# A graph-attention and expert kernel: a new table of slots for the attention phase, scattered rows in a ring of five quads, and x transposed loaded at once

**Profiler page.** How to read it: one execution, slowest core, us unless ns; L and a number is a source line. 1 busy time by engine, 2 the same in 40 slices (tenths; PEclk the granted TensorE clock), 3 DMA queues, 4 the chain that set the end, 5 groups by cost and what they waited for, 6 DMA issues and landing times. The chain is left out here.

```text
span 1933.9 us, 30799 instructions
## 1 busy us (share of the span) xinstructions
PE 1728.6 (89%) x8828; PEld 1419.5 (73%) x8829; DVE 1499.6 (78%) x3364; ACT 1304.4 (67%) x2142; POOL 839.7 (43%) x577
## 2 busy tenths in 40 slices
PE   3899998999999999999999963499999999999995
PEld 3677777776776777777777752388888888888884
DVE  4978788888789788788888854377777877787873
ACT  2458577577577676676676663278787878888784
POOL 0000042352153054054234434257667676767675
PEclk9999999999999999999999985699999999999997
DMA  7632322523434244144222252457566666666564
GB/s 265 215 128 71 120 93 83 164 96 103 130 100 146 83 132 137 64 139 143 79 97 77 88 161 88 175 91 130 98 120 104 112 115 106 119 100 122 99 101 49
DMA packets 156874, 224.56 MB, mean 116 GB/s; under 512 B 14448, under 2 KB 131824, under 8 KB 156784
## 3 DMA queue, kind: packets, MB, share of 16 engines
q1 hardware_dynamic: 103936, 151.85, 24.9%
q0 software_dynamic: 52848, 71.61, 20.7%
HBM read 131.53 MB, written 91.87 MB: 116 GB/s over the span
## 5 line engine op out<-in xcount | busy, mean ns | idle before, releaser
L543 PE MATMUL acc<-arena 128*128 128x512 f32 x3072 | 796.1, 410 | 85.9 <-DVE arena L843 85.4
L543 PEld LDWEIGHTS acc<-arena 128*128 128x128 f32 x3072 | 576.0, 192 | 251.0 <-DVE arena L843 107.1
L1356 POOL DMA_INDIRECT out<-bytes,token x280 | 460.5, 1645 | 228.9 <-DVE bytes L1521 132.1
L496 POOL DMA_INDIRECT lists<-xrow,pos x256 | 362.2, 1415 | 426.9 <-DVE logits L957 163.9
L678 ACT ACTIVATE arena<-q,faint 128x1024 fp32r<-128x1024 f32 x256 | 293.3, 1146 | 145.5 <-DVE q L836 145.2
L843 DVE SCALAR_TENSOR_TENSOR arena<-q,faint,arena 128x1024 fp32r<-128x1024 f32 x256 | 325.7, 1272 | 0.0
L836 DVE SCALAR_TENSOR_TENSOR q<-r_row,bent,bytes 128x1024 f32<-128x1024 f32 x256 | 324.9, 1269 | 0.0
L1507 DVE TENSOR_TENSOR a_lo<-relu,a_hi 128x512 fp32r<-128x512 f32 x280 | 194.0, 693 | 102.4 <-ACT a_hi L1439 92.1
L1437 ACT ACTIVATE relu<-ps_a,bias 128x512 f32<-128x512 f32 x280 | 193.1, 690 | 63.6 <-DVE bias L1474 38.8
L1439 ACT ACTIVATE a_hi<-ps_a,bias 128x512 fp32r<-128x512 f32 x280 | 191.5, 684 | 0.0
L1402 PE MATMUL ps_y<-arena,a_hi 128*128 x1120 | 185.2, 287 | 0.0
(11 more groups left out here) (172 smaller groups left out, 2461.2 us busy)
## 6 DMA issues: line engine op xcount, KB each, us to landing
bytes<-lists SPq DMA_DIRECT2D x70, 520.0 KB, 4.9
xbuf<-x SPq DMA_DIRECT2D x56, 512.0 KB, 3.9
xres<-x SPq DMA_DIRECT2D x32, 512.0 KB, 5.3
xrow<-adjT SPq DMA_DIRECT2D x32, 512.0 KB, 4.8
out<-xres SPq DMA_DIRECT2D x32, 512.0 KB, 3.0
xT_tok<-xT SPq DMA_DIRECT2D x56, 256.0 KB, 3.6
r_row<-row_terms SPq DMA_DIRECT2D x16, 512.0 KB, 4.5
bytes<-L_ffn_expert_w SPq DMA_DIRECT2D x18, 256.0 KB, 6.3
```

What stands on the lines that cost most here:

```text
L496: pool.indirect_dma_start(A["lists"], bass.IndirectOffsetOnAxis(ap=pos[:, g % 2, u, k:k + 1].bitcast(U32), axis=0), xrow[:, g % 2, u, :], ...
L543: done = pe.matmul(acc[a][:, :], gs[:, s, cols], ps[:, n % PRING, ins], start=(s == 0 and i == 0), stop=(s == SLOTS - 1 and i == 2), skip_ ...
L1356: pool.indirect_dma_start(A["out"], bass.IndirectOffsetOnAxis(ap=token[:, s, h, u:u + 1].bitcast(U32), axis=0), y[:, s, h, u, :], None, bo ...
```

**Old kernel.**

- time, median of 3 runs (lowest to highest): 1932.93 us (1930.34 to 1935.77)
- time of the profiled execution: 1935.57 us
- span in its trace: 1933.9 us
- TensorE matmul busy: 1728.6 us (89%)
- TensorE weight load busy (overlaps the matmuls): 1419.5 us (73%)
- VectorE busy: 1499.6 us (78%)
- ScalarE busy: 1304.4 us (67%)
- GpSimd busy: 839.7 us (43%)
- mean granted TensorE clock: 0.958 of full speed

**Reference program.**

```python
def gnn(x, adj, W, a):                      # x: (8, 2048, 256), layer-normalised
    h = x @ W
    s1, s2 = h @ a[:256, 0], h @ a[256:, 0]
    e = leaky_relu(s1[:, :, None] + s2[:, None, :], 0.2)
    att = softmax(where(adj > 0, e, -9e15), axis=-1)
    return elu(att @ h)

def ffn(x, ...):                            # six experts, two for each token
    logits = softmax(relu(x @ router_w1 + router_b1) @ router_w2 + router_b2)
    top_w, top_i = top_k(logits, 2)
    weights = softmax(top_w)
    # each expert: three layers 256 -> 256 -> 256 -> 256 with bias, relu after the first two
    return sum(weights * chosen_expert_outputs)

x = x + gnn(layernorm(x), adj, W, a)
x = x + ffn(layernorm(x), ...)
```

**Modification.** The slot numbers of all engines are written anew, so that an instruction on one engine mostly stands three slots or more behind the one on another engine that it waits for. The projection takes a tile in every second slot instead of four slots in a row. The scattered rows, before two buffers of eight tiles, become five of four tiles, each with a semaphore of its own; the columns of the rows are written in two instructions, one for each quad. The ring q has three buffers instead of four. The semaphore that counted all routing steps is split in two (`picked`, `route`). In the prologue both halves of x transposed of the first graph are loaded without waiting, four conversions of the adjacency matrix instead of eight stand ahead of the first step (four more stand ahead in both), and the vector `a` and the columns of W go to other memory. The core of the diff:

```diff
-QRING = 4
+QRING = 3
+XRING = 5
-        xrow = sb("xrow", [P, 2, HT, ROW], F32)
+        xrow = sb("xrow", [P, XRING, QUAD, ROW], F32)
-        w = sb("w_cols", [P, KF, PW], F32)
+        w = q[:, QRING - 1, 0:KF * PW].rearrange("p (k f) -> p k f", k=KF)
-        arow = U[:, 0, 0:2 * FEAT].rearrange("p (s f) -> p s f", s=2)
+        arow = xTr[:, 1, 0:2 * FEAT].rearrange("p (s f) -> p s f", s=2)
-        EARLY = 8
+        EARLY = 4
...
+        def rows_scattered(n):
+            return (n // XRING + 1) * 16 * QUAD * TOPK
...
 sync, prologue:
+            sp.dma_start(xT0[:, :, :], A["xT_half"][0]).then_inc(xT0_in, 16)
             load_residual(0)
             sp.dma_start(xT1, A["xT_half"][1]).then_inc(xT1_in, 16)
             load_residual(1)
-            sp.wait_ge(wa_ready, 4)
-            sp.dma_start(xT0[:, :, :], A["xT_half"][0]).then_inc(xT0_in, 16)
...
 tensor, slots:
-                    if s in (0, 8) and exists(G - 2):
-                        router_hidden(G - 2, s // 8)
-                    if s % 8 in (1, 2, 3, 4) and exists(G - 1):
-                        project(G - 1, s // 8 * QUAD + s % 8 - 1)
-                    if s == 2 and exists(G - 3):
-                        count_ranks(G - 3)
-                    if s in (3, 11) and exists(G - 2):
-                        router_logits(G - 2, s // 8)
-                    if 9 <= s <= 12 and G % 2 == 0 and bn is not None:
...
+                    if s % 2 == 0 and exists(G - 1):
+                        project(G - 1, s // 2)
+                    if s == 3 and exists(G - 2):
+                        turn_rows(G - 2, 0)
+                    if s == 5 and exists(G - 2):
+                        router_hidden(G - 2, 0)
+                    if 6 <= s <= 9 and G % 2 == 0 and bn is not None:
...
+                    if s == 8 and exists(G - 3):
+                        count_ranks(G - 3)
+                    if s == 8 and exists(G - 2):
+                        router_logits(G - 2, 0)
+                    if s == 0 and exists(G - 3):
+                        router_logits(G - 3, 1)
+                    if s == 11 and exists(G - 2):
+                        turn_rows(G - 2, 1)
+                    if s == 13 and exists(G - 2):
+                        router_hidden(G - 2, 1)
...
 scalar, slots:
-                    if s == 0:
-                        if exists(G - 1):
-                            take_out(G - 1)
-                        if exists(G - 2):
-                            copy_turned(G - 2, 0)
-                        if exists(G - 3):
-                            act.activation(exout[:, :, :], exin[:, :, :], ACT.Exp).then_inc(exout_ready, 1)
-                    if s % 8 in (3, 4, 5, 6) and exists(G - 1):
-                        exp_parts(G - 1, s // 8 * QUAD + s % 8 - 3)
...
+                    if s in (0, 2) and exists(G - 2):
+                        exp_parts(G - 2, 6 + s // 2)
+                    if s == 1 and exists(G - 1):
+                        take_out(G - 1)
+                    if s % 2 == 0 and s >= 4 and exists(G - 1):
+                        exp_parts(G - 1, s // 2 - 2)
+                    if s in (5, 13) and exists(G - 2):
+                        copy_turned(G - 2, s // 8)
+                    if s == 7 and exists(G - 3):
+                        act.activation(exout[:, :, :], exin[:, :, :], ACT.Exp).then_inc(exout_ready, 1)
...
 vector, slots:
-                    if s == 1 and exists(G - 3):
-                        sum_up(G - 3)
-                    if s == 4 and exists(G - 3):
-                        ranks(G - 3)
-                    if s == 5 and exists(G - 2):
-                        add_bias(G - 2, 0)
-                    if s == 13 and exists(G - 2):
-                        add_bias(G - 2, 1)
-                    if s == 14 and even:
-                        score_copy(bn)
-                    if s % 8 in (3, 4, 5, 6) and exists(G - 1):
-                        reciprocal(G - 1, s // 8 * QUAD + s % 8 - 3)
...
+                    if s in (0, 2) and exists(G - 2):
+                        reciprocal(G - 2, 6 + s // 2)
+                    if s % 2 == 0 and s >= 4 and exists(G - 1):
+                        reciprocal(G - 1, s // 2 - 2)
+                    if s == 3 and exists(G - 3):
+                        add_bias(G - 3, 1)
+                    if s == 9 and exists(G - 3):
+                        sum_up(G - 3)
+                    if s == 11 and even:
+                        score_copy(bn)
+                    if s == 11 and exists(G - 3):
+                        ranks(G - 3)
+                    if s == 11 and exists(G - 2):
+                        add_bias(G - 2, 0)
+                    if s == 12 and exists(G - 3):
+                        positions(G - 3)
...
+                    if s == 14 and exists(G - 3):
+                        weight_gap(G - 3)
```

More of the change, by code:

```diff
@@ L285, in attend_stage @@
         rank_ready = sem("rank_ready")
-        scattered = [sem(f"scattered{i}") for i in range(2)]
+        scattered = [sem(f"scattered{i}") for i in range(XRING)]
         raw_in = [sem(f"raw_in{i}") for i in range(RAWS)]
@@ L300, in attend_stage @@
         COLS = C_ROW
[L301 to L304, removed]
+        P_LOGITS, P_BEST, P_INDEX = 1, 1 + QUAD, 1 + 2 * QUAD
+        PICKS = P_INDEX
+        (R_DIF, R_DIFE, R_IDXF, R_CHOSEN, R_SEL, R_SUM, R_RSUM, R_PDIF, R_RANK, R_BASE, R_PLACE, R_POSF, R_POS) = range(1, 14)
+        R_TOK, R_ONE, R_W1, R_W2, R_DW = 17, 18, 19, 21, 23
+        ROUTES = R_DW
         ENDING = HALVES + 3
         FILL = EXPERTS * LAYERS
-        MOMENTS = {4: (0,), 5: (1,), 6: (2,), 7: (3,), 8: (4,), 9: (5, 6), 10: (7,), 11: (8, 9), 12: (10, 11),
-                   13: (12, 13), 14: (14, 15)}
+        MOMENTS = {5: (0,), 6: (1,), 7: (2, 3), 8: (4, 5), 9: (6, 7), 10: (8,), 12: (9,), 13: (10,), 14: (11, 12),
+                   15: (13, 14, 15)}
         SCALE_AT = {(1, 8): 0, (1, 12): 1, (1, 15): 2, (0, 4): 3}
@@ L380, in _ @@
             load_rows(0, 0)
-            load_rows(0, 1)
             for p in range(STAGES, STAGES + EARLY):
                 load_adj(p)
+            load_rows(0, 1)
             for G in range(ENDING):
                 b, bn = G // 2, arriving(G)
+                even, odd = bn is not None and G % 2 == 0, bn is not None and G % 2 == 1
                 for s in range(SLOTS):
@@ L407, in _ @@
-                    if s == 1:
-                        if exists(G - 2):
[L409 to L413, removed]
+                    if s == 0 and G == HALVES:
+                        sp.wait_ge(q_ready, STEPS)
+                        for n in range(RAWS):
+                            load_weight(n)
@@ new lines, in _ @@
+                    if s == 0 and G % 2 == 0 and 0 < G < HALVES:
+                        load_rows(b, 1)
+                    if s == 0 and even:
+                        for c in range(2):
+                            at_least(sp, s_ready, (bn - 1) * (BT // 2) + 7 + c)
+                            load_xT(bn, c)
+                    if s == 0 and odd:
+                        sp.wait_ge(stat_ready, bn * BT + 16)
+                        load_x(bn, 1)
+                    if s == 2 and even:
+                        sp.wait_ge(glo_ready, b * 4 + 3)
+                        load_x(bn, 0)
@@ L414, in _ @@
+                    if s == 3 and exists(G - 2):
+                        store(G - 2, 1)
+                    if s == 6 and even:
                         sp.wait_ge(glo_ready, b * 4 + 4)
                         load_x(bn, 1)
[L416 to L427, removed]
@@ L428, in _ @@
-                    if s == 9:
-                        if exists(G - 1):
-                            store(G - 1, 0)
-                    if s == 10 and bn is not None and G % 2 == 0:
+                    if 7 <= s <= 9 and even:
+                        for c in range(2 * (s - 6), 2 * (s - 6) + 2):
+                            sp.wait_ge(s_ready, bn * (BT // 2) + c - 1)
+                            load_xT(bn, c)
+                    if s == 7 and even:
+                        sp.wait_ge(stat_ready, bn * BT + 4)
+                        load_x(bn, 2)
@@ L432, in _ @@
+                    if s == 9 and exists(G) and G >= 2:
+                        sp.wait_ge(xn_ready, (G - 2) * 2 + 2)
+                        for h in range(2):
+                            sp.wait_ge(x1_saved[G % 2][h], G // 2 * 16)
+                        load_residual(G)
+                    if s == 9 and even:
                         sp.wait_ge(stat_ready, bn * BT + 8)
                         load_x(bn, 3)
-                    if s == 10 and bn is not None and G % 2 == 1:
+                    if s == 10 and odd:
@@ L435, in _ @@
                         sp.wait_ge(glo_ready, bn * 4 + 1)
                         load_x(bn, 2)
[L437 to L441, removed]
+                    if s == 11 and odd:
+                        save_rows(bn)
+                        load_rows(bn, 0)
@@ L442, in _ @@
```

(183 more changed lines are left out.)

132 lines of the change are left out of this document (33 added, 99 removed).

**Predicted.** TensorE was taken to set the attention phase's pace, starved by VectorE's waits. 1932.9 less 50 (idle), 10 (stretching) and 5 (prologue), plus 10 (tail), gave 1878 us, range 1848 to 1912.

**After the run.** Faster: a run takes 1.4% less time than it did.

The changed kernel takes 1905.44 us (median of 4 runs, 1899.09 to 1908.55) against 1931.63 us of the kernel before in the same session: a ratio of 0.9859, 95% interval 0.9827 to 0.9891, so 26 us or 1.4% faster. The profiled execution took 1899.09 us (span 1897.4 us), 6 us under the median and with a mean granted TensorE clock of 0.964 against 0.960 in the other three; that of the kernel before lies 4 us over the median given here. So the two traces show some 10 us more gain than the medians, 36.5 us.

The account below looks back on a forecast made before the run.

Parts of the forecast that it names:

- what bounds the phase: In the attention phase TensorE sets the pace but is starved, 85.4 us of idle standing behind VectorE's low part of the weights.
- the prologue: Before the first step, a wait and four conversions are lost, about 5 us off.
- the tail: After the last step, a longer chain of slots with nothing to hide it gives about 10 us back.
- the steps: In the 256 attention steps, about 50 us of idle time and about 10 us of matmul stretching go.
- the 85.4 us that TensorE stood still behind the low part: TensorE's idle time before attention matmuls, behind VectorE's low part of the weights; about 50 us of it go.
- the stretching of the matmuls: In TensorE's 796.1 us busy, 52 us are stretching and overlapping ends, some hidden starvation; about 10 us go.
- the four consumers: VectorE's reads of logits, denominators, raw scores, exponentials get three or four slots' distance; most of their 136 us waits go.
- The strongest rival: Theory B in the experiments: VectorE's waits only show it ahead, TensorE is at its limit; time stays above 1895 us.
- The prediction's own way to the other side: Waits only move, ScalarE's copies stall the steps, later scatters lengthen the tail 20 us: 1945 us; chance of slower 0.09.

**Why the prediction was right in direction and too high in size.**

**The main cause of the outcome.** VectorE works in program order and makes the operands of every attention step, so a small result that it reads too early holds the steps. The change moved the reading of three such results (denominators, logits, exponentials) away from their producers; their waits fell from 102.5 us to about 1 us, and with these three put back to their old distances alone the kernel took 1919.2 us instead of 1905.4 us, so they carry, net, about 14 of the 26 us gained. The gain is small because three other waits of the same kind stayed or were made new: 55.5 us for the raw scores, 25.4 us for the peak, 21.3 us before the ranks. With these three taken away (the peak taken earlier in GpSimd's queue, the scores read two slots later, the row terms turned one slot earlier) the kernel took 1840.0 us, 65 us less than the changed kernel.

**Right: what bounds the phase.** The prediction said that TensorE sets the pace and starves because VectorE waits. In the run without the three waits TensorE was busy for 970.6 of the 975.9 us of the steps, where the kernel before needed 1076.2 us and the changed one 1038.3 us.

**Right: prologue and tail.** The forecast put 5 us on the prologue, for a wait and four conversions less; the first step starts 5.9 us earlier (43.72 instead of 49.63 us). The traces put it on the conversions: without four of them, each of which had stood behind a load, the stretch from VectorE's first split of the features to its first weights took 1.6 instead of 8.7 us. (In VectorE's order five conversions stand ahead of the first step instead of nine; there are no four more in both.) The earlier loads of x transposed show no gain: VectorE reads the first scores at 27.8 instead of 26.6 us. No run took these two apart. The forecast gave 10 us back in the tail, for the longer chain of slots; from the last step to the expert phase it is 117.3 instead of 108.6 us, and with the denominators, logits and exponentials put back to their old distances 109.2 us, so that these distances are the cause.

**Too high: the steps.** The forecast took 60 us off the steps. The trace of the fastest run shows 37.9 us, and by the medians it is about 28 us (26.2 us, less 5.9 of the prologue and 1.4 of the expert phase, plus the 8.7 us of the tail). One term of the sum was misread: of the 85.4 us that TensorE stood still behind the low part, 20.1 us lie before the first step, in the prologue, so that only 65.3 us were there to gain in the steps. The forecast took 50 us of them; they fell to 48.4 us, by 17 us. Of the stretching of the matmuls, where it took 10 us, 16 us went (796.1 to 779.7 us), in a trace with a high clock. The step that failed is the sentence that the new table puts each of the four consumers, the raw scores among them, three or four slots behind its producer. That holds for denominators (four) and logits (three); the exponentials got two slots instead of one, and their wait went all the same. It does not hold for the raw scores: TensorE's last scores stand in slot 9 and VectorE's copy in slot 11, two slots as before (12 and 14). Their wait grew from 33.3 to 55.5 us, because a VectorE that is no longer held earlier reaches this one sooner: with the three other results read at their old distances again, this wait is 17.2 us. The same result could have been had from the slot numbers in the diff.

**Missed: a consumer behind another engine's queue.** The scatter of 16 row writes used to start at about slot 5 and now starts behind slot 14, where the last columns are written. It takes GpSimd 24 to 25 us during the steps, about six slots, and the peak of the next graph, which VectorE wants at slot 4 of the next round, is queued behind it. The distance between the two instructions that depend on each other grew from one slot to two; the wait went from nothing to 25.4 us, since what it hangs on is what GpSimd does before. With the peak taken between the two quads of the scatter the kernel took 1887.9 us, 17.5 us less.

**Missed: results that share a PSUM bank.** Ranks, raw scores, turned row terms and turned rows all use the PSUM bank X1. In odd halves the ranks may be read only when TensorE has also turned the row terms, at slot 9, two slots before; turning them at slot 8 gave 1889.7 us, 15.8 us less. In even halves the ranks are ready at slot 8, but the bank is free for reading only behind the last scores at slot 9, so the scores could be read later only by moving the ranks too. The Trainium skill's page PSUM — Partial Sum Buffer, section "PSUM bank collisions raise a hardware error", states that two engines on one bank and quadrant at once collide, even at different addresses, and that the hardware does not make one wait. No run here shows a collision, since every version orders these accesses with semaphores; what the traces show is the price of the order, 21.3 us of VectorE's time.

**The strongest rival.** Before the runs the other reading was that VectorE's waits only show it being ahead and that TensorE was at its limit. The run without the three waits (scores, peak, ranks) rules it out as the main account: the time fell by 65 us. It is true of what is left there: VectorE still waits 30 us for logits, and TensorE, from the fourth of the 16 halves on, not once for the low part. The prediction's own way to the other side was that the waits move to ScalarE, held by the copies of accumulators and turned rows, and that the tail grows by 20 us. The waits did move, but not there: in the steps of the changed kernel TensorE stood still 3.8 us for the copy of the accumulators and 48.4 us for VectorE, and the tail grew by 8.7 us. VectorE's wait for ScalarE's high part of the features, 19.2 us, stayed at 19.3 us without the three waits, in a kernel whose TensorE stood still 5 us in all its steps.

**What stays open.** With the three distances (denominators, logits, exponentials) put back, the steps of the trace are 18.9 us longer (1057.2 against 1038.3 us) and the tail 8.1 us shorter. So the distances account for nearly all that was lost in the tail and, as an estimate from the medians and the traces' other stretches (13.8 + 8.1 + 0.7 - 1.2 us), for some 21 of the 28 us or so gained in the steps. This is their price in the new table, where the wait for the denominators came back larger than it had been (94.2 against 37.1 us). The rest was not taken apart by a run: spreading the projections over every second slot and the scatter in five quads moved together. TensorE's clock is a part of the traces' difference (ten stretches of the steps at half clock in the trace before, 41 us, three after, 10 us); whether it is one of the medians' is not shown, since the other three runs of the changed kernel had a mean granted clock of 0.960, and the kernel before 0.956 to 0.962.

**What to carry to other kernels.**

When engines run a table of slots in program order, count for each reading engine the slots back to its producer, and also to what stands ahead of that producer on its engine and to every other access of the same PSUM bank: one reader that is too close takes the gain of the others. Waits in one chain do not add up: the three removed alone gave 17.5, 9.1 and 15.8 us, together 65.4 us, because an engine that is freed of one stands longer at the next. (TensorE's clock also fell more in the single ones: 31, 55 and 38 us of the steps at half clock against 17 us in the kernel with all three; what this cost was not separated.) So judge a wait by the engine that sets the pace, by where TensorE stands still, and try the removal of several at once before calling one harmless.

**What the runs showed of the hardware.**

TensorE's clock can cost something on top of a wait. In the changed kernel the wait for the peak kept TensorE idle for 3.25 to 3.30 us in five odd halves (TensorE's timeline, the 12 matmuls behind it):

```profile
378.94 3.02 PE L546 MATMUL acc<-arena 128*128 128x512 f32 x12 [3.26 <-DVE arena L847]
513.32 4.61 PE L546 MATMUL acc<-arena 128*128 128x512 f32 x12 [3.25 <-DVE arena L847]
649.52 4.57 PE L546 MATMUL acc<-arena 128*128 128x512 f32 x12 [3.30 <-DVE arena L847]
786.10 4.57 PE L546 MATMUL acc<-arena 128*128 128x512 f32 x12 [3.26 <-DVE arena L847]
922.13 3.04 PE L546 MATMUL acc<-arena 128*128 128x512 f32 x12 [3.26 <-DVE arena L847]
```

In three of the five the matmuls took 4.6 instead of 3.0 us. The table by stretch shows why for the fourth (columns: window, its length, then busy time and count of each engine, granted clock, share of the DMA engines, GB/s):

```profile
782.00:786.00 4.00, 0.84 (x4) 0.38 (x2) 4.00 (x18) 1.85 (x4) 0.00 (x0) 1.00 0.10 35
788.00:790.50 2.50, 2.50 (x8) 1.91 (x7) 2.50 (x7) 2.47 (x4) 0.00 (x0) 0.50 0.00 0
791.00:795.00 4.00, 4.00 (x17) 2.80 (x15) 4.00 (x8) 3.99 (x9) 0.00 (x0) 1.00 0.00 0
```

The granted clock was 0.50 of full speed, the lower of the two levels (1.2 and 2.4 GHz), and full again by 791 us. The three halves with such a fall lasted 66.6 us, the other two 65.0 us: 1.6 us more. That the wait brought the fall is not shown: with the peak taken earlier the wait was gone, and the clock fell in nine stretches of the steps instead of three, all of them in even halves.

A busy share tells little of this. TensorE's matmul share of the span was 89% before and 90% after; without the three waits it was 92%, while the time went 1931.6, 1905.4, 1840.0 us. The Trainium skill, in Trainium Kernel Development and Optimization, section "Performance Expectations", calls matmul busy time a bad metric of the distance to the limit; this case agrees, and the run with denominators, logits and exponentials read at their old distances adds that the visible idle time misleads too: it was 5 us shorter there and the kernel 14 us slower.
